# Graph attention: the chain of maxima gets a semaphore of its own and moves to earlier slots; weights, sums and additions come one slot sooner

## What was changed

The three distances go from 12, 13 and 14 to 11, 12 and 13 slots. The link's matmuls count in `link_ps`, and who reads their results waits for that. On TensorE the first two come before the sums of slots 0 and 1, the last two behind the count of slots 1 and 2. On VectorE the lane scans go to the end of slot 0, and the scans over tiles, the second lane scans, the shares and the fading of the sums each one slot sooner; ScalarE's two links likewise.

```diff
--- before.py
+++ after.py
@@ -1223,7 +1223,7 @@
     kv, trec, places, breaks, links = m["kv"][layer], m["trec"], m["places"], m["breaks"], m["chain"]
     WIDTH = G + 1
 
-    WEIGH, SUM, ADD = (QUADS + n for n in (4, 5, 6))
+    WEIGH, SUM, ADD = (QUADS + n for n in (3, 4, 5))
     RING = 2 * QUADS
 
     SUMMED, ENDED, ENTERED, SUNK, SHARED, LINKS = 2, 4, 10, 13, 14, 16
@@ -1261,9 +1261,9 @@
         source_in, weight_in, spot_in, place_in, cut_in = ([sem(f"{n}{b}") for b in (0, 1)] for n in (
             "source_in", "weight_in", "spot_in", "place_in", "cut_in"))
         rows_in = [[sem(f"rows_in{b}{q}") for q in range(QUADS)] for b in (0, 1)]
-        (cleared, made_hot, products, multiplied, reduced, edge_there, apart, hot_there, weighted, added, linked,
+        (cleared, made_hot, products, link_ps, multiplied, reduced, edge_there, apart, hot_there, weighted, added, linked,
          columns, decayed, grown, begun) = (sem(n) for n in (
-            "cleared", "made_hot", "products", "multiplied", "reduced", "edge_there", "apart", "hot_there", "weighted",
+            "cleared", "made_hot", "products", "link_ps", "multiplied", "reduced", "edge_there", "apart", "hot_there", "weighted",
             "added", "linked", "columns", "decayed", "grown", "begun"))
         block = inner.enter_context(nc.Block())
 
@@ -1418,19 +1418,19 @@
                     later, q = divmod(s + 1, QUADS)
                     if at.has(-later):
                         last = queries(at, later, q)
+                    if s == 0 and linking:
+                        turn_scores(at, b).then_inc(link_ps, 1)
+                    if s == 1 and linking:
+                        take_ends(at, b).then_inc(link_ps, 1)
                     back, q = behind(s, SUM)
                     if at.has(back):
                         last = sums(at, back, q)
-                    if s == 0 and linking:
-                        last = turn_scores(at, b)
-                    if s == 1 and linking:
-                        last = take_ends(at, b)
-                    if s == 2 and linking:
-                        last = spread_enters(at)
-                    if s == 3 and linking:
-                        last = turn_below(at)
                     if last is not None:
                         last.then_inc(products, 1)
+                    if s == 1 and linking:
+                        spread_enters(at).then_inc(link_ps, 1)
+                    if s == 2 and linking:
+                        turn_below(at).then_inc(link_ps, 1)
 
             queries(Turn(pe, 0), 0, 0).then_inc(products, 1)
             turns_of(pe, step)
@@ -1455,12 +1455,14 @@
                                ).then_inc(hot_there, 1)
 
             def enter_columns(at, b):
+                at.wait(link_ps, 4, -1)
                 act.activation(column[:, :], enter_out, ACT.Copy).then_inc(columns, 1)
                 act.activation(begins[:, :], hot_t[:, b, 0, 0:1], ACT.Copy).then_inc(columns, 1)
                 at.wait(columns, 2, 0)
                 act.activation(decay[:, :], drop_out, ACT.Exp, scale=begins[:, 0:1]).then_inc(decayed, 1)
 
             def grow(at, b):
+                at.wait(link_ps, 4, 0)
                 act.activation(ring[:, b, :, LEAD:LEAD + HEADS], grown_out.rearrange("p (h t) -> p t h", h=HEADS), ACT.Exp
                                ).then_inc(grown, 1)
 
@@ -1471,9 +1473,9 @@
                         at.wait(products, QUADS, s + 1)
                     if at.has():
                         edge_parts(at, s)
+                    if s == 2 and linking:
+                        enter_columns(at, b)
                     if s == 3 and linking:
-                        enter_columns(at, b)
-                    if s == 4 and linking:
                         grow(at, b)
                     back, q = behind(s, WEIGH)
                     if at.has(back):
@@ -1517,12 +1519,14 @@
                 link_up(at, dve.tensor_tensor(score[b][:, :, :], score[b][:, :, :], extra, ALU.add), 0)
 
             def scan_lanes(at, b):
+                at.wait(link_ps, 4, -3)
                 at.wait_pair(cut_in[b], 16 * (HEADS + 1), 1)
                 link_up(at, dve.tensor_tensor_scan(forward[:, :], cut[b][:, 0:P], score_t, -BIG, ALU.add, ALU.max), 0)
                 link_up(at, dve.tensor_tensor_scan(backward[:, ::-1], cut[b][:, 1:P + 1][:, ::-1], score_t[:, ::-1], -BIG,
                                                    ALU.add, ALU.max), 0)
 
             def scan_tiles(at, b):
+                at.wait(link_ps, 4, -2)
                 half = HEADS * WIDTH
 
                 def flat(rows):
@@ -1594,19 +1598,19 @@
                     if at.has():
                         scores(at, s)
                     if s == 1 and linking:
-                        scan_lanes(at, b)
+                        scan_tiles(at, b)
                     if s == 2 and linking:
-                        scan_tiles(at, b)
+                        sink(at, b)
                     if s == 3 and linking:
-                        sink(at, b)
-                    if s == 4 and linking:
                         share(at, b)
                     over, w = behind(s, WEIGH)
                     if at.has(over):
                         weigh(at, over, w)
                     if adding:
                         add(at, back, q, [(n + 1, n) for n in range(QUAD - 1)])
-                    if s == 5 and linking:
+                    if s == 0 and linking:
+                        scan_lanes(at, b)
+                    if s == 4 and linking:
                         held[:] = windows_at(nc, m, dve, (at.now - 1) * G)
                         sink_sums(at)
                     if s >= QUADS - 2 and at.has(-1):
```

## The program it belongs to

```python
# per layer: n = 6250 nodes, H, C = 4 heads x 32, 100000 edges sorted by dst
def _tconv(x, src, dst, ea, Wq, bq, Wk, bk, Wv, bv, We, Ws, bs):
    q, k, v = ((x @ W + b).reshape(n, H, C) for W, b in ...)
    e = (ea @ We).reshape(-1, H, C)
    kj = k[src] + e
    alpha = jnp.einsum('ehc,ehc->eh', q[dst], kj) / jnp.sqrt(jnp.float32(C))
    amax = jax.ops.segment_max(alpha, dst, num_segments=n)
    ex = jnp.exp(alpha - amax[dst])
    denom = jax.ops.segment_sum(ex, dst, num_segments=n)
    w = ex / (denom[dst] + 1e-16)
    msg = (v[src] + e) * w[:, :, None]
    out = jax.ops.segment_sum(msg, dst, num_segments=n).reshape(n, D)
    return out + x @ Ws + bs

x = _layernorm(x + mlp(segment_sum(edge_attr_128, dst), x, u))
h = jax.nn.relu(_tconv(x, src, dst, edge_weight, ...))    # layer 1
h = jax.nn.relu(_tconv(h, src, dst, edge_weight, ...))    # layer 2
return _layernorm(x + h)
```

## Where the time went without the edit

| | before |
|---|---|
| median of 3 runs | 3685.18 us (3684.74 to 3685.95) |
| profiled execution, its own time | 3687.83 us |
| its span | 3686.1 us |
| PE busy (share, instructions) | 2316.0 us (63%, 14712) |
| DVE busy | 1983.6 us (54%, 5388) |
| ACT busy | 1152.1 us (31%, 3674) |
| POOL busy | 2032.6 us (55%, 2306) |
| mean granted TensorE clock | 0.637 of full speed |
| gathers, L1351 on POOL | 1664, 1690.7 us busy |

### One profiled run, no edit

The page is one execution under the profiler, slowest core; times in us unless marked ns, Lnnn a source line. Parts: engine busy times, 40 slices in busy tenths (PEclk is TensorE's granted clock), DMA queues, the critical chain, the costliest instruction groups (busy, mean ns, idle before and its releaser), DMA issues. The chain is left out here.

```text
span 3686.1 us, 67584 instructions
## 1 busy us (share of the span) xinstructions
PE 2316.0 (63%) x14712; PEld 1816.6 (49%) x14713; DVE 1983.6 (54%) x5388; ACT 1152.1 (31%) x3674; POOL 2032.6 (55%) x2306
## 2 busy tenths in 40 slices
PE   5567999636666666666666662566666666666630
PEld 3435899524555555455554331455555545555530
DVE  5554222235666656656656431566565656665666
ACT  1001555213333333333334220233333333333331
POOL 3500222446666666666663447466666666666626
PEclk6656999756666666665656555566656666665565
DMA  7896111223333333333334003233333333333421
GB/s 204 224 262 195 37 37 37 83 82 104 110 111 111 109 112 110 109 105 110 106 112 53 29 34 116 81 111 110 112 109 111 112 110 104 111 106 111 95 33 54
DMA packets 276049, 384.84 MB, mean 104 GB/s; under 512 B 121804, under 2 KB 207772, under 8 KB 275676
## 3 DMA queue, kind: packets, MB, share of 16 engines
q0 software_dynamic: 80768, 220.05, 21.7%
q1 hardware_dynamic: 145628, 163.04, 14.3%
q10 hardware_dynamic: 49536, 0.55, 0.7%
HBM read 360.42 MB, written 23.02 MB: 104 GB/s over the span
## 5 line engine op out<-in xcount | busy, mean ns | idle before, releaser
L1351 POOL DMA_INDIRECT wide<-kv,a_source x1664 | 1690.7, 1016 | 890.2 <-issue 459.4
L1385 PE MATMUL psum<-wide,a_hot 128*128 128x136 f32 x3328 | 858.8, 417 | 449.8 <-DVE acc L1579 288.7
L1385 PEld LDWEIGHTS psum<-wide,a_hot 128*128 128x128 f32 x3328 | 695.3, 293 | 567.9 <-DVE acc L1579 304.7
L1579 DVE TENSOR_TENSOR acc<-acc,psum 128x136 f32 x1664 | 488.6, 294 | 868.9 <-remote 634.8
L1374 PE MATMUL psum<-wide,a_hot_t 128*128 x4992 | 677.6, 290 | 424.3 <-issue 188.4
L1374 PEld LDWEIGHTS psum<-wide,a_hot_t 128*128 128x128 bf16 x4992 | 515.4, 115 | 581.2 <-issue 493.4
L1441 ACT ACTIVATE a_edge_q<-psum 128x16 f32<-128x16 f32 x416 | 74.4, 179 | 1739.9 <-remote 1305.6
L1449 ACT ACTIVATE a_hot<-iota_n,a_spot 128x128 f32<-128x128 f32 x1664 | 526.6, 390 | 29.0 <-PE psum L1385 16.0
L1498 DVE TENSOR_TENSOR a_product<-psum,wide 128x512 f32<-128x512 f32 x416 | 284.7, 684 | 194.4 <-remote 64.4
L1453 ACT ACTIVATE a_hot<-a_hot,ones 128x512 f32<-128x512 f32 x416 | 300.2, 722 | 13.6
L1501 DVE TENSOR_REDUCE a_score<-a_product 128x16 f32<-128x512 f32 x416 | 286.1, 688 | 14.4
(11 more groups left out here) (262 smaller groups left out, 2275.4 us busy)
## 6 DMA issues: line engine op xcount, KB each, us to landing
acc<-in_edge_attr SPq DMA_DIRECT2D x344, 192.0 KB, 3.7
a_place<-places SPq DMA_DIRECT2D x104, 512.0 KB
wide<-kv,a_source POOLq DMA_INDIRECT x1664
kv<-acc SPq DMA_DIRECT2D x49, 128.0 KB
kv<-p_pairs SPq DMA_DIRECT2D x49, 128.0 KB
c_node<-drec ACTq DMA_DIRECT2D x344, 1.5 KB
a_cut<-breaks SPq DMA_DIRECT2D x208, 8.1 KB
acc<-in_x SPq DMA_DIRECT2D x49, 64.0 KB
```

Of the source, the lines that this page charges most:

```text
L1351: pool.indirect_dma_start(out=ring[:, at.b, n, :], out_offset=None, in_=kv[:, :], in_offset=bass.IndirectOffsetOnAxis(ap=source[at.b][:, n ...
L1385: last = pe.matmul(sum_out(q, t), hot[q % 2][:, t, :], ring[:, (at.b + back) % 2, q * QUAD + t, LEAD:KV], start=True, stop=True, skip_grou ...
L1579: dve.tensor_tensor(here, here, sum_out(q, t), ALU.add).then_inc(added, 1)
```

## On the chip

The edit hardly moved the run time (+0.12%).

The kernel after takes 3687.99 us (median of 32 runs, 3682.65 to 3700.83), the kernel before, in the runs beside it, 3684.66 us (32 runs). The ratio is 1.0012, 95% interval 1.0007 to 1.0018: 0.1% slower, within the band of 0.2% that counts as unchanged here. The profiled execution after took 3693.61 us, its span is 3691.9 us.

What follows compares the result with a forecast made beforehand. GpSimd's gathers, with their waits for the products count, were taken to set the attention stages' pace. About 60% of 52 x 6.6 = 343 us, 205 us, was to come off, giving 3480 us, range 3340 to 3630 us.

Steps and rivals of the forecast that it cites:

- GpSimd's 1.316 us a gather (42.1 us a group): Attention stages: gather 1.016 us plus step 0.30 to 0.31 us; never waiting, a group needs 42.1 us, against 48.7 us.
- the sign: Attention timeline: TensorE's last link matmul recorded at 2800.10, ScalarE starting at 2806.63, GpSimd at 2807.41, after its last gather began.
- gathers and slots wait for each other in a ring with too little slack: Attention ring with three spare slots: gathers and steps seem to wait for each other; one more slot lets GpSimd run four ahead.
- 60% of the possible gain (343 us): Over 52 attention groups, 6.6 us each could give 343 us; VectorE and TensorE's slot handovers leave about 60%, 205 us.
- A semaphore of its own for the links: Attention links: their waits leave the products count, at two or three waits on the new semaphore; no separate gain given.
- The slower way that was named: Attention: late release is TensorE's or the links', extra slot unused, load and links cost 1 us a group: 3737 us; slower 0.09.

## Review

### Why the prediction was wrong

- **What bounds the kernel was misread.** The prediction took GpSimd's 1.316 us a gather (42.1 us a group) as the pace that a looser ring would approach, and forecast 205 us off 3685 us. The kernel took 3687.99 us, ratio 1.0012 (1.0007 to 1.0018). GpSimd's waits for the count were about 151 us in 1000 us before and 157.8 us after. GpSimd's own pace was not the error: with gathers that never wait for the ring it issued a group's 32 in 40 us, but the group then took 72.7 us.
- **The main cause: while GpSimd issues a train of gathers, many of TensorE's semaphore counts are seen late, and most late ones come only when the train has stopped.** The train stops when GpSimd itself has to wait for the count. One more quad of lead moves that stop one quad further ahead and gives nothing back: before, 74 of some 95 late counts in each layer came with GpSimd 2 quads (of 4 gathers each) ahead of the slot's number; after, 72 and 68 with GpSimd 3 quads ahead, and the late time stayed at about 510 us a layer. With the ring's wait removed (gathers into other memory, two quads of room) the kernel took 4659.57 us and a count was up to 36.5 us late. With no gathers it took 2993.52 us, with no count over 0.04 us late. These two runs move the time by +972 and -694 us, far beyond the spread of the repeated runs, and fix the cause on the gathers, not on the ring's depth.
- **The prediction saw the sign and drew the wrong arrow.** It noted that TensorE's count made at 2800.10 us was seen at 2806.63 us, shortly after the last gathered quad would have landed, and concluded that gathers and slots wait for each other in a ring with too little slack. That step failed. GpSimd's wait is not what the others suffer from; it is the pause in which most late counts get through, and without it the kernel took 972 us more. If slots waited for gathers, some instruction would have to wait for the landed quad; ScalarE, VectorE and GpSimd all woke within 0.8 us, and of these only VectorE ever waits for gathered rows. The prediction said that it could not explain the late count, and counted on 60% of the possible gain (343 us) all the same. The gain was nothing.
- **A semaphore of its own for the links** could only help if the count waited behind the links' matmuls. After the change the link's count and the slot's count, made by matmuls over 1 us apart, were seen at 2812.72 and 2812.81 us, together.
- **The slower way that was named came closest**: a release that is TensorE's own, a slot not used, and links at 1 us a group for 3737 us. Its direction was right and its price too high. With the links moved and the distances left as they were, the kernel was 0.25% slower than before (1.0015 to 1.0034), some 9 us, 0.2 us a group. Where these 9 us arise is not shown. The links' waits are longer after the whole change, but they do not account for it. A line of the list of groups of before:

```profile
L1406 PE MATMUL psum<-ones,a_enter 1*128 1x1 f32 x208 | 50.4, 343 | 97.6 <-DVE atab L1538 69.7 <-DVE atab L1539 20.2 <-DVE a_enter L1537 4.4
```

And two lines of the same list after:

```profile
L1406 PE MATMUL psum<-ones,a_enter 1*128 1x1 f32 x208 | 47.0, 326 | 161.5 <-DVE atab L1543 127.5 <-DVE atab L1542 28.6 <-DVE atab L1538 2.7
...
L1536 DVE TENSOR_TENSOR_SCAN atab<-a_link,psum 1x132 f32<-1x132 f32 x52 | 21.4, 411 | 85.0 <-remote 79.7 <-PE psum L1401 5.3
```

TensorE stands 161.5 us in front of the spread values (L1406) where it stood 97.6 us, and VectorE now meets a late link count of its own (79.7 us "remote" before the scans over tiles). With the links alone moved, the same two waits are 36.4 us and 14.5 us, although that kernel has the 9 us. What grew there is the late time of the slots' counts: 577 and 550 us in the two layers, where before has 521 and 499 us.

- **What stays open** is the way in which the gathers hold a count. It is neither the bytes (64 bytes a row in place of 1 KB: 3699.68 us, the same lateness) nor GpSimd's being busy (copies in place of gathers: 3076.21 us, none late), and it needs a train (one gather in a quad: 3028.19 us, 2 late counts in each layer, both at that layer's first 16 gathers, which come in a row). A train does not hold a count until its end: where GpSimd issued 64 gathers in a row at a layer's start, one count came through 33 us late while gathers flowed, and the next 9.5 us after they had ended. TensorE's own matmuls slow as well, one in 1.4 us in the long train of the kernel whose gathers never wait; so it may be TensorE's completions that are held up and not the counts alone, and no run here separates the two. Many counts in a train do come at once. Why those and not the others was not tried, and neither was the same traffic issued from another engine's queue.

### What to carry to other kernels

When several engines wake in the same instant from a count that was made microseconds before, treat the delay as a thing of its own and find what ends it, before working out what more slack would bring: a wait that ends together with the delay may be what ends it. A cheap test is to take the suspected wait away altogether, with the data sent elsewhere, because the sign of the answer separates two readings: faster, and the engines waited for each other; slower, and the wait was what let the count through. Where GpSimd issues long trains of gathers and the rest of the chip paces itself by TensorE's counts, measure the kernel with the gathers left out (here 19% less) before moving work between slots.

### What the runs showed of the hardware

- A TensorE count made inside a train of indirect gathers can be seen late. In trains of up to 16 gathers (both kernels, outside the first groups) it was mostly 2 to 8 us. In the first group's 64 gathers it was up to 33.4 us, and up to 36.5 us in the trains of 32 of the kernel whose gathers never wait for the ring. Without gathers it was at most 0.04 us.
- In the kernels before and after most late counts came 1 to 2.3 us after the last gather's end. After longer trains it was often 4 to 5.6 us, and 9.5 us after 64 gathers, and some counts came through while the gathers flowed.
- TensorE's own matmuls slow down in a long train: one in 1.4 us, with 1.1 us idle and no wait among them, in the kernel whose gathers never wait. Without gathers twelve took 0.9 to 1.7 us.
- Two counts of TensorE in different semaphores, over 1 us apart by the records, arrived 0.09 us apart. That they share a path which was held up is a reading; only the arrival is measured.
- The lateness did not change with the size of the gathers: rows of 64 bytes and of 1 KB give 517 and 515 us of late time in the first layer. With one gather in four, and so with pauses, only 4 of 416 counts were over 1 us late.
- In the profile such a wait is put down to "remote", and in the kernels without late counts that releaser disappears from ScalarE's waits.
